# Cross attention products in plain fp32 instead of split high and low parts, with new orders of work, in an eight-core decoder layer

**Trace summary.** The page is one execution under the profiler, slowest core; times in us unless marked ns, Lnnn a source line. Parts: engine busy times, 40 slices in busy tenths (PEclk is TensorE's granted clock), DMA queues, the critical chain, the costliest instruction groups (busy, mean ns, idle before and its releaser), DMA issues.

```text
span 104.6 us, 1358 instructions; the slowest of 8 cores (103.4 to 104.6 us)
## 1 busy us (share of the span) xinstructions
PE 94.1 (90%) x479; PEld 64.0 (61%) x479; DVE 74.9 (72%) x119; ACT 58.8 (56%) x114; POOL 5.8 (6%) x14
## 2 busy tenths in 40 slices
PE   4999495999999999999999999999999799999700
PEld 2433133565667665778486777789677679786500
DVE  1200307646999666999789899799798999896640
ACT  5200008035449858364996996998869879900040
POOL 5000000000000000000000000002000009400000
PEclk9999999999999999999999999999999999999985
DMA  2899989999999999999999999999997000000005
GB/s 53 171 289 311 299 304 340 345 348 316 349 331 352 338 335 291 316 301 354 299 302 321 360 331 290 360 351 301 251 396 304 24 0 0 0 6 0 0 10 165
DMA packets 7558, 25.67 MB, mean 245 GB/s; under 512 B 1120, under 2 KB 1376, under 8 KB 7552
## 3 DMA queue, kind: packets, MB, share of 16 engines
q1 hardware_dynamic: 7424, 25.36, 75.0%
q10 hardware_dynamic: 128, 0.23, 0.6%
HBM read 25.13 MB, written 0.46 MB: 245 GB/s over the span
## 4 chain that ended last, share of the span: by engine, by line
PE 75%; DMA 11%; DVE 4%; SPq 3%; ACT 2%; issue 1%; DVEq 0%
PE bank L305 20%; PE bank L486 11%; DMA w_raw<-w_all 11%; PE bank L317 10%; PE bank L328 10%; PE bank L408 4%; PE bank L345 3%; PE bank L455 2%; PE bank L437 2%; SPq L238 2%; PE bank L365 2%; PE bank L383 2%; PE bank L338 2%; PE bank L373 2%; DVE z L972 1%; PE bank L498 1%
## 5 line engine op out<-in xcount | busy, mean ns | idle before, releaser
L858 DVE TENSOR_TENSOR w_lo<-w_raw,w_hi 128x1024 fp32r<-128x1024 f32 x30 | 35.9, 1218 | 3.2 <-ACT w_hi L658 3.1
L658 ACT ACTIVATE w_hi<-w_raw 128x1024 fp32r<-128x1024 f32 x22 | 22.6, 1052 | 18.8 <-DMA w_raw<-w_all 18.0
L328 PE MATMUL bank<-w_raw,x_t 128*112 128x512 f32 x40 | 18.7, 598 | 1.4 <-DMA w_raw<-w_all 1.4
L328 PEld LDWEIGHTS bank<-w_raw,x_t 128*112 128x112 f32 x40 | 6.6, 176 | 9.8 <-issue 8.3
L305 PE MATMUL bank<-w_hi,xz_hi 128*112 128x512 f32 x28 | 11.6, 413 | 1.1 <-ACT w_hi L658 1.0
L305 PE MATMUL bank<-w_hi,xz_lo 128*112 128x512 f32 x28 | 11.1, 395 | 0.0
L317 PE MATMUL bank<-w_lo,xz_hi 128*112 128x512 f32 x28 | 9.7, 443 | 0.0
L1143 POOL TENSOR_TENSOR ln<-ln,minus_half 112x1 f32<-112x1 f32 x2 | 4.3, 2144 | 83.3 <-DVE ln L940 83.3
L305 PEld LDWEIGHTS bank<-w_hi,xz_hi 128*112 128x112 f32 x28 | 4.9, 174 | 3.6 <-issue 1.9
L519 PE MATMUL bank<-warm 128*128 128x512 f32 x8 | 5.6, 868 | 1.5 <-DVE warm L1036 1.5
L317 PEld LDWEIGHTS bank<-w_lo,xz_hi 128*112 128x112 f32 x28 | 4.8, 175 | 3.0 <-issue 1.5
(11 more groups left out here) (137 smaller groups left out, 160.6 us busy)
## 6 DMA issues: line engine op xcount, KB each, us to landing
w_raw<-w_all SPq DMA_DIRECT2D x40, 512.0 KB, 14.2
ct<-ctx_tok SPq DMA_DIRECT2D x3, 512.0 KB, 15.7
cf_raw<-ctx_feat SPq DMA_DIRECT2D x2, 752.0 KB, 14.2
x_t<-x_feat SPq DMA_DIRECT2D x2, 224.0 KB, 5.6
a_raw<-lora_a SPq DMA_DIRECT2D x1, 256.0 KB, 17.7
b_raw<-lora_b_bias SPq DMA_DIRECT2D x1, 256.0 KB, 18.3
out<-y SPq DMA_DIRECT2D x1, 224.0 KB, 2.5
out<-y ACTq DMA_DIRECT2D x1, 224.0 KB, 3.1
```

The source lines that it names most:

```text
L328: last = pe.matmul(ACC[g][0:S, :], x_t[:, KK * ck + kk, :], w_raw[c % RING][:, kk, :], start=(name in OPENS and kk == 0), stop=(name in CL ...
L658: return act.activation(to, frm, ACT.Copy)
L858: return dve.tensor_tensor(to, a, b.bitcast(F32), ALU.subtract)
```

**Timings so far.**

| | before |
|---|---|
| time, median of 2 runs | 106.95 us (106.36 to 107.54) |
| time of the profiled execution | 106.38 us |
| span of its slowest core | 104.6 us |
| TensorE busy / weight loads | 94.1 us (90%) / 64.0 us (61%) |
| VectorE busy | 74.9 us (72%) |
| ScalarE busy | 58.8 us (56%) |
| DMA | 25.67 MB, mean 245 GB/s |
| chain that ended last | PE 75%, DMA 11%, DVE 4%, SPq 3%, ACT 2% |

**Task.**

```
x = layernorm(x + self_attention(x))        # rotary, causal, 16 heads of 64, Wq Wk Wv Wo
a = einsum('bqd,bkd->bqk', x, ctx)          # cross attention: ctx is both key and value, 375 x 1024
c = einsum('bqk,bkd->bqd', softmax(a), ctx)
x = layernorm(x + c)
y = x @ W.T + bias + lora(x)                # 1024 x 1024, rank 16, adapter chosen by batch element
x = layernorm(x + y)
```

**Patch.**

- cross scores: one plain fp32 product per k tile (z_feat by cf_raw) in place of three fp32r products; cf_hi, cf_lo and xz_lo of this stage, and the steps that made them, are gone.
- cross values: one plain fp32 product per context tile and half (cp_feat by ct_mid) in place of three; ct_lo, cp_lo and their steps are gone. ct_mid is the context less its row mean, still written by one pass.
- the identity is added to the two diagonal blocks of a weight chunk in one VectorE instruction instead of two.
- some steps change their engine (keep_z_mean, round_a, keep_v(1), ctx_mean(2), round_ct(1) and others to VectorE, round_x(1) and keep_qk(0) to ScalarE), cf_raw has its own buffer and its load no longer waits for the self attention scores, and the lists of all engines and of the loads are ordered anew.

```diff
-        cf_raw, cf_lo = [at(n, [P, KT, LKE], qk_at, dt) for n, dt in (("cf_raw", F32), ("cf_lo", F32R))]
-        cf_hi = tile("cf_hi", [P, KT, LKE], F32R)
+        cf_raw, z_feat = tile("cf_raw", [P, KT, LKE]), tile("z_feat", [P, KT, S])
...
-        ct_lo = [at(f"ct_lo{c}", [P, D], ct_at[c], F32R) for c in range(CC)]
-        ct_hi = [tile(f"ct_hi{c}", [P, D], F32R) for c in range(CC)]
+        ct_mid = [tile(f"ct_mid{c}", [P, D]) for c in range(CC)]
...
-        cp_hi, cp_lo = [tile(n, [P, CC, S], F32R) for n in ("cp_hi", "cp_lo")]
+        cp_feat = tile("cp_feat", [P, CC, S])
...
             def load_cf(n):
-                sp.wait_ge(prob_steps[2], SCORED)
-                sp.wait_ge(prob_steps[3], SCORED)
                 sp.dma_start(cf_raw[:, fours(n), :], ctx_feat[:, fours(n), :]).then_inc(cf_in[n], 16)
...
-            load_w(*range(2, 7))
+            load_w(*range(2, 8))
             sp.dma_start(turn[:, :], rotary).then_inc(turn_in, 16)
-            load_w(*range(7, 28))
+            load_w(*range(8, 32))
+            load_ct(1)
             load_ct(0)
-            load_ct(1)
-            load_w(*range(28, 32))
             load_cf(0)
+            load_ct(2)
+            load_low()
             load_cf(1)
-            load_ct(2)
-            load_w(*range(32, 35))
-            load_low()
-            load_w(*range(35, 40))
+            load_w(*range(32, 40))
...
             def cscore_high(n):
-                need(cf_steps[n], CF_REST)
+                need(cf_in[n], 16)
                 need(z_steps[n], Z_ROUNDED)
-                cscores(f"cs{n}h", n, ((xz_hi, cf_hi), (xz_hi, cf_lo)))
-
-            def cscore_low(n):
-                need(cf_steps[n], CF_REST)
-                need(z_steps[n], Z_REST)
-                cscores(f"cs{n}l", n, ((xz_lo, cf_hi),))
+                cscores(f"cs{n}h", n, ((z_feat, cf_raw),))
...
             def mix(n, part):
                 name = f"mx{n}{part}"
-                tiles = (0,) if part in "ac" else (1, 2)
-                terms = ((cp_hi, ct_hi), (cp_hi, ct_lo)) if part in "ab" else ((cp_lo, ct_hi),)
-                need(cp_steps[tiles[0] > 0], CP_ROUNDED if part in "ab" else CP_REST)
+                tiles = (0,) if part == "a" else (1, 2)
+                need(cp_steps[tiles[0] > 0], CP_ROUNDED)
                 for c in tiles:
-                    need(ct_steps[c], CT_REST)
-                    for a, w in terms:
-                        last = pe.matmul(MIX[n][0:S, :], a[:, c, :], w[c][:, half(n)],
-                                         start=(name in OPENS and c == tiles[0] and w is terms[0][1]),
-                                         stop=(name in CLOSES and c == tiles[-1] and w is terms[-1][1]))
+                    need(ct_steps[c], CT_ROUNDED)
+                    last = pe.matmul(MIX[n][0:S, :], cp_feat[:, c, :], ct_mid[c][:, half(n)],
+                                     start=(name in OPENS and c == tiles[0]), stop=(name in CLOSES and c == tiles[-1]))
...
             native(3)
             high(4)
+            low(4)
+            native(6)
+            low(5)
             high(5)
-            native(6)
-            low(4)
-            low(5)
             turn_qk(0)
...
             cscore_high(0)
+            turn_means()
+            turn_z_mean()
             turn_z(1)
-            cscore_low(0)
-            turn_means()
+            correct()
             cscore_high(1)
-            turn_z_mean()
-            cscore_low(1)
-            correct()
-            keep_warm()
             keep_warm()
             keep_warm()
             turn_cp()
-            mix(0, "a")
-            mix(0, "b")
-            mix(0, "d")
-            mix(0, "c")
-            mix(1, "d")
-            mix(1, "c")
+            keep_warm()
             mix(1, "a")
             mix(1, "b")
+            mix(0, "b")
+            turn_z2(1)
+            mix(0, "a")
+            ffn("f0", "hh", 2)
+            ffn("f0", "lh", 2)
+            ffn("f0", "lh", 3)
+            ffn("f0", "hl", 3)
             turn_z2(0)
-            turn_z2(1)
...
             def add_residual(c):
                 wait_raw(dve, c)
                 dve.wait_ge(ident_set, 1)
-                for kk in range(KK):
-                    k = KK * (c % CK) + kk
-                    block_cols = slice(P * (k % GROUP), P * (k % GROUP) + P)
-                    to = w_raw[c % RING][:, kk, block_cols]
-                    dve.tensor_tensor(to, to, ident[:, :], ALU.add).then_inc(residual_in[c % RING], 1)
+                first = KK * (c % CK) % GROUP
+                to = w_raw[c % RING].rearrange("p k (b c) -> p (k b) c", c=P)[:, first:first + GROUP + 2:GROUP + 1, :]
+                dve.tensor_tensor(to, to, ident[:, :].unsqueeze(1).broadcast_to([P, KK, P]),
+                                  ALU.add).then_inc(residual_in[c % RING], 1)
```

More of the change, by code:

```diff
@@ L54 @@
 NATIVE = (0, 1, 2, 3, 6, 9, 12, 15, 18, 21,)
[L56 to L60, removed]
+OPENS = ("hi0", "hi4", "hi9", "hi12", "hi18", "res1", "hi22", "res0", "cs0h", "mx1a", "mx0b", "f0hh2",
+          "fahh2", "fbhh2",)
+CLOSES = ("hi3", "lo7", "lo10", "hi14", "lo16", "lo30", "hi20", "hi27", "cs1h", "mx1b", "mx0a", "f0lh1",
+          "falh1", "fblow",)
+LAST_CHUNK = (3, 7, 10, 14, 16, 20, 27, 30,)
 RESIDUAL = (F0, F0 + 1, F1 + 2, F1 + 3)
@@ L66 @@
 HEADS_DONE, HEADS_ROUNDED, HEADS_REST = 1, 2, 3
-CT_SUMMED, CT_BACK_SET, CT_ROUNDED, CT_REST = 1, 2, 3, 4
-CF_ROUNDED, CF_REST = 1, 2
-Z_SET, Z_TURNED, Z_ROUNDED, Z_REST = 1, 2, 3, 4
+CT_SUMMED, CT_BACK_SET, CT_ROUNDED = 1, 2, 3
+Z_SET, Z_TURNED, Z_ROUNDED = 1, 2, 3
 LN_AGGR, VAR_SET, RSTD_SET, BACK_SET = 1, 2, 3, 4
 CSCORED, CTOPPED, CSHIFTED, CEXPED, CINVERTED = 1, 2, 3, 4, 5
-CP_TURNED, CP_ROUNDED, CP_REST = 1, 2, 3
+CP_TURNED, CP_ROUNDED = 1, 2
 MIXED, Z2_SET, Z2_TURNED, Z2_ROUNDED, Z2_REST = 1, 2, 3, 4, 5
@@ L176, in build @@
         residual_added = sems("residual_added", 2)
-        x_steps, cf_steps, heads_steps, cp_steps = [
-            sems(n, 2) for n in ("x_steps", "cf_steps", "heads_steps", "cp_steps")]
+        x_steps, heads_steps, cp_steps = [sems(n, 2) for n in ("x_steps", "heads_steps", "cp_steps")]
         qk_steps, prob_steps, ct_steps = sems("qk_steps", 4), sems("prob_steps", 4), sems("ct_steps", CC)
@@ L433, in keep_warm @@
                 need(z_steps[1], Z_SET)
-                need(z_steps[0], Z_ROUNDED)
-                need(cf_steps[0], CF_ROUNDED)
                 for k in range(GROUP):
-                    pe.matmul(KEEP_WARM[0:S, 0:LKE], xz_hi[:, k, :], cf_hi[:, k, :], start=True, stop=True)
+                    pe.matmul(KEEP_WARM[0:S, 0:LKE], xz_hi[:, k, :], xz_hi[:, 0:GROUP, :].rearrange("p k s -> p (k s)")[:, 0:LKE],
+                              start=True, stop=True)
             def turn_cp():
@@ L471, in need_ffn_bank @@
                     else:
-                        need(cp_steps[0], CP_REST)
+                        need(cp_steps[0], CP_ROUNDED)
             def ffn(p, term, ck):
@@ L534, in _ @@
             high(8)
+            mask_scores(0)
             high(10)
-            mask_scores(0)
-            low(10)
[L538 to L544, removed]
+            score(0)
+            high(11)
+            low(11)
+            native(12)
+            low(8)
+            high(13)
+            native(15)
+            low(10)
             low(14)
             low(13)
-            native(15)
+            high(14)
             turn_qk(2)
-            residual(0)
-            turn_prob(1)
             native(18)
             turn_qk(3)
-            high(19)
[L554 to L557, removed]
-            high(20)
[L559 to L572, removed]
+            turn_prob(1)
+            residual(1)
+            turn_prob(0)
+            high(17)
+            mask_scores(1)
+            high(16)
+            score(1)
+            low(17)
+            low(19)
+            high(19)
+            low(16)
+            high(22)
+            native(21)
+            head_out(0)
+            high(23)
+            residual(0)
+            turn_prob(2)
+            turn_prob(3)
+            low(22)
+            low(20)
+            low(23)
+            high(20)
             high(24)
+            high(25)
+            high(28)
             head_out(1)
@@ L576, in _ @@
             low(24)
-            high(25)
+            high(29)
             low(27)
+            high(26)
             low(26)
-            high(26)
-            high(28)
             high(27)
-            high(29)
+            low(31)
+            low(29)
+            high(31)
+            turn_z(0)
             high(30)
-            turn_z(0)
+            low(28)
             low(30)
[L587 to L590, removed]
             cscore_high(0)
+            turn_means()
+            turn_z_mean()
             turn_z(1)
-            cscore_low(0)
-            turn_means()
+            correct()
             cscore_high(1)
-            turn_z_mean()
-            cscore_low(1)
-            correct()
```

(273 more changed lines are left out.)

56 lines of the change are left out of this document (removed).

**Outcome.** Run time went up by 1.2%.

| | before | after |
|---|---|---|
| time, median | 106.56 us (10 runs) | 108.09 us (11 runs) |
| ratio after / before | | 1.0124, 95% interval 1.008 to 1.0167 |
| time of the execution whose page is shown | 106.38 us | 108.09 us, on another chip, where the kernel before took 106.33 us |
| span of the core on its page | 104.6 us | 105.5 us |
| TensorE busy / weight loads | 94.1 / 64.0 us | 95.2 / 61.7 us |

What follows compares the result with a forecast made beforehand. TensorE was taken to bound the kernel: +1.5 us of product work, -0.7 us of idle time given back and +0.2 us make +1.0 us on 106.4 to 107.5 us; predicted 107.8 us, range 106.0 to 109.4 us.

Steps and rivals of the forecast that it cites:

- the term of the scores: Cross attention scores: eight plain products of 376 columns at 0.63 us replace fp32r triples at 0.57 us, +0.5 us.
- TensorE bounds the stretch, and its work grows: First split chunk through feed-forward stage: TensorE's own work sets the time; plain products add +1.5 us, all on the chain.
- The values: +1.0 us, and 0.7 us given back by the new order: Cross attention values: six plain products add +1.0 us; feed-forward products between the turns of z2 recover 0.7 us idle.
- The relief of VectorE and ScalarE: ct_lo and cf_lo (3.8 and 3.4 us of VectorE) and ScalarE's cf_hi go; mostly beside the path, TensorE did not wait.
- the strongest way to the other side: 9 us off VectorE and ScalarE bring rounded chunks earlier and close small gaps; 2 us gained would give 105.5 us.
- The early order: Early order of work, hi5 behind chunk 6: may cost 0.1 to 0.3 us.
- One set of keep_warm: Softmax: one of three sets moves behind the turn of the probabilities, costing about as much there as it saves ahead.

**Why the prediction was right, and which terms were off.**

The prediction said 107.8 us, about 1.0 us slower, within 2%. The measured time is 108.09 us, ratio 1.0124, which is 1.3 us. The mechanism was right, but the term of the scores was put at half its size, the waits that the small products covered were not seen, and a part of the closeness of the sum is luck.

**TensorE bounds the stretch, and its work grows: right.** This is the main cause of the loss. Plain fp32 costs more TensorE time than three fp32r products: two plain products of 512 columns take 1.72 us, six fp32r ones 1.40. With both cross attention products made plain in the old kernel and nothing reordered, the time rose by 3.2% and 3.3% on two chips. With the scores alone put back in split form under the new orders, the ratio to the kernel before was 1.0037 (0.999 to 1.0085) in place of 1.0124 (1.008 to 1.0167); the two were measured on different chips. The Trainium skill (FP8 and Floating Point Precision, TensorE Precision Notes) says that true FP32 takes 4 passes through the array; the trace comes near it: 0.86 us for a plain product of 512 columns, 0.23 for an fp32r one, 3.7 times as long.

**The term of the scores, +0.5 us: mis-sized.** It is +0.98 us of products (2.53 + 2.73 against 1.53 + 0.68 + 1.38 + 0.69), and +1.12 us for the whole stage. The prediction priced an fp32r product of 376 columns at 0.19 us, from the first group of eight in 1.52 us; a later group of eight took 1.38 us, 0.17 each. So 24 x 0.19 = 4.56 us stood for what took 4.28, and 8 x 0.63 = 5.04 for what took 5.26 (the first half 2.53, just as priced, the second 2.73). Both errors are small and both went the same way, which halved the difference.

**What the prediction did not see: the small products covered waits.** In the old order the lo products (those of the small split parts of z) stood between the turn of z (its transpose, made on TensorE) and its first use, and between the mean of z and the correction. With those products gone and nothing moved, TensorE was idle for 0.40 us before the copy of z and 0.42 us before the mean of z, and the score stage took 7.78 us instead of 5.90. In the changed kernel the turn of the mean of z and the second turn of z run in the 0.54 us in which the means are copied, the copy of z is made during the correction, and the stage takes 7.02 us. So of some 0.9 us that the stage lost beside the products, the new order of the scores gives back 0.76 us. The forecast neither charged nor credited them.

**The values: +1.0 us, and 0.7 us given back by the new order: both right in size.** The stretch is the value products with the turns (transposes) of the two halves of their result, z2. With plain products in the old order it took 0.97 us more than before. In the kernel before, TensorE was idle for 0.56 us ahead of the second turn of z2, waiting for VectorE. With the other turn put among the value products and four groups of feed-forward products ahead of this one, the wait is gone, and putting the turns back together in the changed kernel made this stretch 0.7 us longer (6.63 against 5.95 us). The stage as a whole took 5.95 us instead of 5.75, +0.20, where the forecast had +0.3.

**The relief of VectorE and ScalarE is worth nothing ahead of the scores: right.** They do 12.8 us less, and the first score product comes 0.22 us later, not earlier. ScalarE has the time as waits: it stands 3.35 us before it can keep the first half of z. The gain of 2 us by this relief, which the prediction named as the strongest way to the other side, did not come (by its own sum it would have given 105.8 us and not 105.5). But VectorE's room is not free everywhere: with the values in split form VectorE had 4.1 us more to do, the value stage was 0.6 us shorter and the feed-forward stage 1.1 us longer, with TensorE waiting for rests of weights.

**The early order, 0.1 to 0.3 us:** 0.22 us on core 0, 0.12 in the median of the cores, but the cores of the kernel before differ by 1.4 us there. It was not tested apart, so this agreement shows nothing.

**One set of keep_warm costs behind the turn of the probabilities what it saves ahead: right in sum.** From the end of the scores to the first value product it is 2.64 us instead of 2.68.

**Not in the forecast: the feed-forward stage is 0.19 us shorter.** In the old order with plain products it took 16.97 us as before, and in the changed kernel with the turns together 16.87, so the gain comes with the new order and not with the relief; which step of the order brings it stays open. This, 0.1 us at the values and 0.04 at the softmax made up for half of the 0.6 us by which the scores were priced too low. That half is luck.

**What to carry to other kernels.**

When TensorE is the engine that never stops, three fast products are cheaper than one plain one (0.70 against 0.86 us at 512 columns), and work saved on engines that wait anyway paid nothing here. Take the price of a product from a group in the middle of its kind, not from the first one. Before removing small products, look at what they cover: here 0.8 us without work on TensorE came out from under them, and nearly all of it could be hidden again by moving turns and the correction into the gaps.

**What the runs showed of the hardware.**

- When TensorE had been without work for 2.72 us (from about 76.8 to 79.56 us in a run where the exponential came late), its granted clock was 0.50 (1.2 GHz) from 80 to 83 us, though it was busy again by then. The first ten instructions of the values took 5.23 us instead of 4.29, and the set of keep_warm ahead of them 1.25 us instead of 0.69. A wait of 2.2 us in ScalarE's queue thus cost some 3.7 us on that core (2.2 + 0.9 + 0.6, an estimate from these durations). In the kernel before, keep_warm fills the gap of the softmax, and the clock stays at 1.00.
- On two of the chips the edited kernels had stretches of 5 us and more at a granted clock of 0.81 while TensorE was busy without a gap (four fp32r products 1.05 us instead of 0.93), and the kernel before took 109.7 and 111.2 us instead of 106.6, with mean clocks of 0.89 to 0.97 on its cores. With the same work on all eight cores, core 0 in the first profile of either kernel showed 1.00 from 5 to 92 us. The Trainium skill (TensorE: Matmul & The Clock Gate, Seeing it yourself) describes a peak-current limit that takes a die to 13/16 of the clock, 81.2%; the trace agrees with that figure.
